# A fused graph-layer kernel on one Trainium2 core: the search loops unrolled, top-8 results kept in place, degree steps spread over blocks, x scaled on GpSimd

**Trace summary.** One profiled execution on the slowest core, in us unless ns is written; L12 is line 12 of the kernel. 1 busy time (PEld: TensorE's weight loads), 2 busy tenths in 40 slices (PEclk: granted clock), 3 DMA queues, 4 the chain that ended last, 5 costly groups with the idle time before them and its releaser, 6 DMA issues.

```text
span 3022.7 us, 27505 instructions
## 1 busy us (share of the span) xinstructions
PE 2717.9 (90%) x9604; PEld 1609.7 (53%) x9604; DVE 2286.4 (76%) x988; ACT 1037.2 (34%) x1272; POOL 812.2 (27%) x702
## 2 busy tenths in 40 slices
PE   0246789999999988889999999999999989999998
PEld 0123334444687765546666666666666644444444
DVE  5888888765688777999898999999998950445334
ACT  0000000000566664455666666666666620000000
POOL 0000000000000000005454544555544515775510
PEclk9867899999999999999999999999999999999999
DMA  9999999887689960013333433333333369998984
GB/s 403 389 389 389 406 410 399 331 302 278 247 331 361 349 243 9 0 49 93 102 116 100 124 98 111 105 111 113 102 115 103 121 262 345 360 365 334 341 333 154
DMA packets 95454, 702.14 MB, mean 232 GB/s; under 512 B 12716, under 2 KB 26076, under 8 KB 61980
## 3 DMA queue, kind: packets, MB, share of 16 engines
q1 hardware_dynamic: 85884, 680.13, 59.9%
q0 software_dynamic: 9504, 21.22, 2.2%
HBM read 692.83 MB, written 8.47 MB: 232 GB/s over the span
## 4 chain that ended last, share of the span: by engine, by line
PE 56%; DVE 7%; DMA 2%; SPq 0%; ACT 0%; issue 0%; POOL 0%; DVEq 0%; ACTq 0%
PE score_ps L1032 23%; PE prod_ps L911 16%; PE prod_ps L1049 10%; PE score_ps L1024 5%; DVE top_at L754 3%; DVE top L750 3%; PE prod_ps L979 2%; DMA late_ring<-adj_tiles 1%; PE score_ps L1092 0%; PE score_ps L1083 0%; DMA whole_ring<-adj_tiles 0%; DMA y_rows<-x_y 0%; SPq L376 0%; PE score_ps L970 0%; DVE lower_ring L694 0%
## 5 line engine op out<-in xcount | busy, mean ns | idle before, releaser
L428 POOL TENSOR_TENSOR lower_quarters<-quarters,upper_piece 128x512 fp32r<-128x512 f32 x416 | 538.8, 1295 | 532.0 <-ACT upper_piece L534 531.0
L911 PE MATMUL prod_ps<-ring,y 128*128 128x512 f32 x1152 | 522.0, 616 | 112.1 <-DMA ring<-adj_tiles 90.9
L634 DVE TENSOR_TENSOR col_acc<-col_acc,ring 128x4096 f32<-128x4096 f32 x112 | 495.6, 4425 | 120.7 <-DMA ring<-adj_tiles 119.9
L911 PE MATMUL prod_ps<-late_ring,y_late 128*128 128x512 f32 x1024 | 443.7, 594 | 3.4 <-DMA late_ring<-adj_tiles 3.4
L911 PEld LDWEIGHTS prod_ps<-ring,y 128*128 128x128 f32 x1152 | 227.0, 198 | 400.3 <-issue 378.5
L1032 PE MATMUL score_ps<-z_h,z_stage_h 128*128 128x512 f32 x1024 | 378.8, 451 | 0.0
L550 ACT COPY scores_odd<-score_ps 128x1024 f32<-128x1024 f32 x256 | 258.9, 1013 | 266.1 <-PE score_ps L1032 236.2
L550 ACT COPY scores_even<-score_ps 128x1024 f32<-128x1024 f32 x256 | 258.8, 1013 | 251.1 <-PE score_ps L1032 235.9
L1032 PE MATMUL score_ps<-z_l,z_stage_h 128*128 128x512 f32 x1024 | 324.4, 398 | 0.0
L911 PEld LDWEIGHTS prod_ps<-late_ring,y_late 128*128 128x128 f32 x1024 | 194.0, 191 | 243.0 <-issue 241.6
L1032 PE MATMUL score_ps<-z_h,z_stage_l 128*128 128x512 f32 x1024 | 320.3, 394 | 0.0
(11 more groups left out here) (118 smaller groups left out, 2415.3 us busy)
## 6 DMA issues: line engine op xcount, KB each, us to landing
ring<-adj_tiles SPq DMA_DIRECT2D x128, 2048.0 KB, 9.7
late_ring<-adj_tiles SPq DMA_DIRECT2D x76, 2048.0 KB, 9.0
whole_ring<-adj_tiles SPq DMA_DIRECT2D x56, 2048.0 KB, 8.5
quarters<-adj_tiles SPq DMA_DIRECT2D x208, 512.0 KB, 4.0
x_y<-x_part SPq DMA_DIRECT2D x12, 512.0 KB, 3.6
y<-x_part SPq DMA_DIRECT2D x1, 4096.0 KB, 14.3
work<-d_row POOLq DMA_DIRECT2D x8, 512.0 KB, 7.9
y_rows<-x_y SPq DMA_DIRECT2D x8, 512.0 KB, 5.4
```

The lines of the kernel that those rows point to most:

```text
L428: nc.gpsimd.tensor_tensor(lower_quarters[:, b, at_c], quarters[:, b, at_c], upper_pieces[i % 4][:, :].bitcast(fp32), ALU.subtract).then_in ...
L634: nc.vector.tensor_tensor(col_acc[:, :], col_acc[:, :], ring_slot(n, h), ALU.add).then_inc(s_summed, 1)
L911: last = nc.tensor.matmul(prod_ps[:, ds((m % 2) * SB + c * BANK, BANK)], stationary(b), moving(b * SB + c * BANK), start=start and b == 0, ...
```

**Timings so far.**

| what | value |
|---|---|
| time, median of 3 (lowest to highest) | 3026.67 us (3024.44 to 3032.18) |
| profiled execution, its own time / span | 3024.51 us / 3022.7 us |
| PE (TensorE) busy | 2717.9 us, 90% |
| DVE (VectorE) busy | 2286.4 us, 76% |
| ACT (ScalarE) busy | 1037.2 us, 34% |
| POOL (GpSimd) busy | 812.2 us, 27% |
| mean of one MAX8 / FIND_INDEX8 (64 each) | 8684 / 8683 ns |
| mean of one upper piece (ACT, 416) / lower piece (POOL, 416) | 623 / 1295 ns |

**Computes.**

```python
def lap_mul(A, x):
    d = 1.0 / jnp.sqrt(jnp.sum(A, axis=-1))
    return d[:, None] * (A @ (d[:, None] * x))
z = leaky_relu(lap_mul(A, x) @ W1 + b1, negative_slope=0.1)
sq = jnp.sum(z * z, axis=-1)
d2 = jnp.maximum(sq[:, None] + sq[None, :] - 2.0 * (z @ z.T), 0.0)
S = jnp.exp(-jnp.sqrt(d2 + 1e-10) / 2.0)
S = jnp.where(ranks_of(-S) < 4, S, 0.0)        # only the four nearest of each row stay
out = lap_mul(S + A, x) @ W2 + b2
x = layernorm(x + out)
```

**Patch.** In the programs of TensorE, ScalarE, VectorE and GpSimd the search loops are written out, so that addresses and semaphore values are constants. MAX8 and FIND_INDEX8 write into `top[:, t]` and `top_at[:, t]`, of which `best` and `near` are views, so the three small copies of each block on VectorE are gone. TensorE takes its stationary block straight from `z_h` and `z_l`, so ScalarE's two staging copies are gone. VectorE's steps for the new degrees, which stood together behind one block, are spread over three. The scaling of x moves from VectorE to GpSimd. ScalarE copies two chunks, and then rounds two pieces, where it took them in turn; TensorE's order is as before, a piece behind each chunk.

```diff
     LAG = PER + 4
     BEHIND = (BLOCKS - LAG) // 2
     PIECES = 8
+    PB = PIECES // HALF
+    PCOLS = SB // PB
     PERIOD = 2 * SUPERS
     EARLY = BLOCKS // (2 * SUPERS)
     LATE = SUPERS - EARLY
...
         gathered = [at(f"gathered{i}", B + i * PER * K * F * WORD, [P, PER * K * F]) for i in range(2)]
         late_ring = at("late_ring", C, [P, 2 * 2 * HCOLS])
         y2_h = at("y2_h", 6 * ROWS, [P, 2, HALF * F], fp32r)
-        upper_pieces = [at("upper_piece0", 6 * ROWS + SB * WORD, [P, BANK], fp32r),
-                        at("upper_piece1", 6 * ROWS + (SB + BANK) * WORD, [P, BANK], fp32r),
-                        at("upper_piece2", E + (HCOLS + 3 * SB + 4 * P) * WORD, [P, BANK], fp32r),
-                        sb("upper_piece3", [P, BANK], fp32r)]
+        upper_pieces = [at(f"upper_piece{i}", (6 * ROWS + SB * WORD if i < 2 else E + (HCOLS + 3 * SB) * WORD)
+                           + i % 2 * PCOLS * WORD, [P, PCOLS], fp32r) for i in range(4)]
+        UP = len(upper_pieces)
 
         y_stage = at("y_stage", 6 * ROWS + SB * WORD, [P, 2, HALF * F])
...
         d1 = sb("d1", [P, BLOCKS])
         d2 = d1
         sq = sb("sq", [P, BLOCKS])
-        best = sb("best", [P, BLOCKS, K])
-        sim = best
-        near = sb("near", [P, BLOCKS, K], u32)
+        top = sb("top", [P, BLOCKS, 8])
+        top_at = sb("top_at", [P, BLOCKS, 8], u32)
+        best = sim = top[:, :, 0:K]
+        near = top_at[:, :, 0:K]
         small = sb("small", [P, 4, PER])
         dist = sb("dist", [P, 2, PER, K])
-        top = sb("top", [P, 2, 8])
-        top_at = sb("top_at", [P, 2, 8], u32)
-        gate = sb("gate", [P, 1])
         stat = sb("stat", [P, 4, PER])
...
 
             def lower_pieces(w):
                 for i in range(PIECES):
-                    b, at_c = i // 2, ds(i % 2 * BANK, BANK)
+                    b, at_c = i // PB, ds(i % PB * PCOLS, PCOLS)
                     pool.wait_ge(s_upiece, w * PIECES + i + 1)
                     nc.gpsimd.tensor_tensor(lower_quarters[:, b, at_c], quarters[:, b, at_c],
-                                            upper_pieces[i % 4][:, :].bitcast(fp32), ALU.subtract
+                                            upper_pieces[i % UP][:, :].bitcast(fp32), ALU.subtract
                                             ).then_inc(s_lpiece, 1)
+
+            def scale_x(g):
+                pool.wait_ge(s_xg, g * 16 + 16)
+                pool.wait_ge(s_deg, g * 3 + 3)
+                v = x_y2[:, :].rearrange("p (b f) -> p b f", f=F)
+                nc.gpsimd.tensor_tensor(v, v, d2[:, g * PER:(g + 1) * PER].unsqueeze(2).to_broadcast([P, PER, F]),
+                                        ALU.mult).then_inc(s_y2, 1)
 
             def lower_y2(gg, h):
                 pool.wait_ge(s_y2h, gg * 2 + h + 1)
                 nc.gpsimd.tensor_tensor(y2_l[:, h, :], y2_now[:, h, :], y2_h[:, h, :].bitcast(fp32),
                                         ALU.subtract).then_inc(s_y2l, 1)
 
+            scale_x(0)
             lower_y2(0, 0)
             lower_y2(0, 1)
-            lower_pieces(0)
-            with pool.Fori(1, EARLY) as gg:
-                with pool.Fori(1, PERIOD) as w:
-                    lower_pieces(w + (gg - 1) * PERIOD)
-                lower_y2(gg, 0)
-                lower_pieces(gg * PERIOD)
-                lower_y2(gg, 1)
-            with pool.Fori((EARLY - 1) * PERIOD + 1, 2 * BEHIND) as w:
+            for w in range(2 * BEHIND):
+                if w > 0 and w % PERIOD == 0:
+                    lower_y2(w // PERIOD, 0)
                 lower_pieces(w)
-
-            pool.wait_ge(s_kept, 2 * BLOCKS)
+                if w > 0 and w % PERIOD == 0:
+                    lower_y2(w // PERIOD, 1)
+                if w % PER == PER - 1:
+                    scale_x(w // PER + 1)
+
+            scale_x(SUPERS - 1)
+            pool.wait_ge(s_at, BLOCKS)
             pool.wait_ge(s_y2st, 16 * SUPERS)
             for g in range(SUPERS):
...
 
             def upper_piece(w, i):
-                if i % 2 == 0:
-                    act.wait_ge(s_quarter[i // 2], w * 16 + 16)
-                if not (isinstance(w, int) and w * PIECES + i < 4):
-                    act.wait_ge(s_piece, w * PIECES + i - 3)
-                nc.scalar.copy(upper_pieces[i % 4][:, :], quarters[:, i // 2, i % 2 * BANK:(i % 2 + 1) * BANK]
+                if i % PB == 0:
+                    act.wait_ge(s_quarter[i // PB], w * 16 + 16)
+                if w * PIECES + i >= UP:
+                    act.wait_ge(s_piece, w * PIECES + i + 1 - UP)
+                nc.scalar.copy(upper_pieces[i % UP][:, :], quarters[:, i // PB, i % PB * PCOLS:(i % PB + 1) * PCOLS]
                                ).then_inc(s_upiece, 1)
 
             def upper_y2(gg, h):
                 act.wait_ge(s_y2now[h], gg * 16 + 16)
                 nc.scalar.copy(y2_h[:, h, :], y2_now[:, h, :]).then_inc(s_y2h, 1)
 
-            def stage_z(t, p):
-                nc.scalar.copy(z_stage_h[:, p, :], z_h[:, ds(t * P, P)].bitcast(fp32))
-                nc.scalar.copy(z_stage_l[:, p, :], z_l[:, ds(t * P, P)].bitcast(fp32)).then_inc(s_zst, 1)
-
-            def search(t, p, first=False, w=None, y2=None, last=False):
-                if not first:
-                    act.wait_ge(s_at, t - 1)
-                for c in range(PER):
-                    act.wait_ge(s_chunk, t * PER + c + 1)
-                    nc.scalar.copy(scores[p][:, c * SB:(c + 1) * SB],
-                                   score_ps[:, (c % 2) * SB:(c % 2 + 1) * SB]).then_inc(s_evac, 1)
-                    if c == 1 and not last:
-                        stage_z(t + 1, 1 - p)
-                    if w is not None and not (last and c >= PIECES - 2):
-                        upper_piece(w + (c + 2) // PIECES, (c + 2) % PIECES)
-                    if y2 is not None and c == PIECES // 2:
-                        upper_y2(*y2)
-
-            def searches(w, y2=None, last=False):
-                for p in range(2):
-                    search(w + LAG + p, p, w=w + p, y2=y2 if p else None, last=last and p == 1)
-
-            def similarities(g):
+            def distance_root(g):
                 act.wait_ge(s_dist, g * 2 + 2)
                 nc.scalar.activation(dist[:, 0], dist[:, 0], ACT.Sqrt).then_inc(s_exp, 1)
+
+            def similarity(g):
                 act.wait_ge(s_exp, g * 2 + 1)
                 nc.scalar.activation(dist[:, 1], dist[:, 0], ACT.Exp, scale=-0.5).then_inc(s_exp, 1)
-                act.wait_ge(s_deg, g * 4 + 2)
+
+            def degree_root(g):
+                act.wait_ge(s_deg, g * 3 + 2)
                 nc.scalar.activation(small[:, 1, :], small[:, 0, :], ACT.Sqrt).then_inc(s_deg_root, 1)
 
-            act.wait_ge(s_zl, SUPERS)
-            act.wait_ge(s_prod_half, 2 * PROD2)
-            stage_z(0, 0)
-            search(0, 0, True)
-            search(1, 1, True)
-            with act.Fori(1, PER // 2 + 1) as q:
-                for p in range(2):
-                    search(q * 2 + p, p)
-            similarities(0)
-            with act.Fori(PER // 2 + 1, LAG // 2) as q:
-                for p in range(2):
-                    search(q * 2 + p, p)
-            upper_y2(0, 0)
-            upper_y2(0, 1)
-            upper_piece(0, 0)
-            upper_piece(0, 1)
-            search(LAG, 0, w=0)
-            search(LAG + 1, 1, w=1)
-
-            with act.Fori(0, EARLY - 1) as n:
-                for g in range(2):
-                    start = n * PERIOD + g * SUPERS
-                    with act.Fori(1, 3) as q:
-                        searches(start + q * 2)
-                    similarities(n * 2 + g + 1)
-                    if g == 0:
-                        searches(start + 6)
-                        searches(start + 8)
-                searches(n * PERIOD + PERIOD - 2, y2=(n + 1, 0))
-                search(n * PERIOD + (PERIOD + LAG), 0, w=n * PERIOD + PERIOD, y2=(n + 1, 1))
-                search(n * PERIOD + (PERIOD + LAG + 1), 1, w=n * PERIOD + (PERIOD + 1))
-            searches(2 * BEHIND - 2, last=True)
-            similarities(SUPERS - 1)
+            def search(t):
+                if t >= 2:
+                    act.wait_ge(s_at, t - 1)
+                w, g = t - LAG, t // PER - 1
+                for q in range(PER // 2):
+                    for c in (2 * q, 2 * q + 1):
+                        act.wait_ge(s_chunk, t * PER + c + 1)
+                        nc.scalar.copy(scores[t % 2][:, c * SB:(c + 1) * SB],
+                                       score_ps[:, c % 2 * SB:(c % 2 + 1) * SB]).then_inc(s_evac, 1)
+                    if w >= 0:
+                        for i in range(w * PIECES + q * PB + PB, w * PIECES + q * PB + 2 * PB):
+                            if i < 2 * BEHIND * PIECES:
+                                upper_piece(i // PIECES, i % PIECES)
+                    if q == 2 and w > 0 and w % PERIOD == PERIOD - 1 and w + 1 < 2 * BEHIND:
```

(151 more changed lines are left out.)

**Predicted.** TensorE was taken to bound the search from block 12 on, VectorE's savings counting only before. 3026.7 us minus 8 gained plus 135 of waits gave about 3154; 3152 us was predicted, 3105 to 3172 to hold 8 times in 10.

**After the run.** The edit cost 4.4% of the run time.

The changed kernel takes 3156.64 us (median of 4, 3156.07 to 3163.32) against 3025.56 us before: ratio 1.0435, 95% interval 1.0413 to 1.0458. It is 131 us slower. The forecast was 3152 us, 3105 to 3172.

What follows compares the result with a forecast made beforehand.

Steps and rivals of the forecast that it cites:

- Where the time would be lost: From block 12 on, each pair's even piece comes one chunk later; TensorE waits about 0.5 to 0.7 us.
- How much: 52 blocks with four pairs: 208 TensorE waits of 0.65 us, about 135 us lost.
- The sum: Whole kernel: 3026.7 us, minus 8 gained, plus 135 lost, about 3154 us.
- The gain ahead of the pieces: First twelve blocks, between VectorE's passes: of 11.1 us, removed copies and degree steps give back about 8.
- What would lie off the path: GpSimd's scaling of x and VectorE's savings from block 12 on would not count in the time.
- The other side: From block 12 on, constant addresses quicken TensorE or ScalarE and GpSimd hand over sooner: about 3015 us; chance of faster 0.12.

**Why the prediction was right: a lead that became one chunk too short.**

From block 12 on TensorE multiplies pieces of A (128 x 512) behind its score chunks; ScalarE rounds a piece to its upper part, GpSimd subtracts that to get the lower part, and TensorE waits for the lower part. The main cause of the 131 us is the place of the rounding in ScalarE's program. The kernel before took 3025.56 us and the kernel with the whole change 3156.64; with all of the change kept but ScalarE's order put back, one piece rounded behind each copy and two chunks ahead of its use, it took 3013.45 us (the kernel before beside it 3023.39).

- **Where the time would be lost.** The prediction said that rounding both pieces of a pair behind the pair's second copy puts the even piece one chunk later, while TensorE wants it at the old place, and that TensorE would wait once in each of 208 pairs. The trace after shows this: TensorE sat idle before a piece's first matmul, for GpSimd's lower part, 207 times and 90.3 us in all, against 3.7 before, and started the even piece 3.04 or 2.95 us after the second copy's start (two pairs of the timeline) in place of 2.41; the odd piece was in time. The same order put into the kernel before, with nothing else changed, made that kernel 5.4% slower; the whole change with its pairs kept, but each rounded one piece further ahead, took 3015.30 us. So neither the rest of the change nor the grouping cost anything; the shortened lead does.
- **How much.** The sum took 0.65 us for each wait, 135 in all. Measured was 0.68, or 141.2 us, and that this is so near is partly luck. The sum put TensorE 0.2 us behind GpSimd's end, from the very first pieces; in the two pairs of the timeline it is 0.16 and 0.07. And it left out that the second matmul then starts 0.31 or 0.34 us behind the first, where 0.23 was usual. The one makes good for most of the other. In the total, 6 us too little loss and 2.4 us too little gain offset each other in part as well. The idle time in TensorE's rows (90.3 us, 0.43 for each pair) is less than the cost, since the count of a wait ends with the first matmul, and since it begins only at the modelled end of the matmul ahead, which lies behind the usual start of the piece: in the kernel before, these two matmuls end at 1705.76 by the model, and the piece's first one starts at 1705.60.

```profile
1705.14 0.62 PE L1032 MATMUL score_ps<-z_h,z_stage_l 128*128 128x512 f32 x2
1705.60 0.39 PE L1049 MATMUL prod_ps<-upper_piece,y_h 128*128 128x512 f32 x1
```

  Whoever wants the cost should take the length of the stretch of the pieces, 1220.1 us against 1078.9, and not the idle column.
- **The gain ahead of the pieces.** Expected were about 8 us, from the time between VectorE's passes (MAX8 and FIND_INDEX8) over the first blocks; it was 10.4 (174.3 us for ten searches, 184.7 before). The term was too small by 2.4 us. The timeline of VectorE after the change, around the degree steps of the first group:

```profile
1297.48 0.17 DVE L755 SCALAR_TENSOR_TENSOR dist<-top,sq 128x32 f32<-128x32 f32 x1
1297.57 8.69 DVE L735 MAX8 top<-scores_even 128x8 f32<-128x8192 f32 x1
1306.18 0.16 DVE L761 TENSOR_SCALAR dist<-dist 128x32 f32<-128x32 f32 x1
1306.29 0.09 DVE L739 MATCH_VALUE_LOAD top_at<-top,scores_even 128x8 f32 x1
1306.37 8.69 DVE L739 FIND_INDEX8 top_at<-top,scores_even 128x8 uint32<-128x8192 f32 x1
1314.97 0.17 DVE L765 TENSOR_REDUCE small<-dist 128x8 f32<-128x32 f32 x1
1315.06 0.17 DVE L766 COPY top<-dist 128x32 f32<-128x32 f32 x1
1315.14 8.69 DVE L735 MAX8 top<-scores_odd 128x8 f32<-128x8192 f32 x1
```

  The same place in the kernel before:

```profile
1311.31 8.69 DVE L754 FIND_INDEX8 top_at<-top,scores_even 128x8 uint32<-128x8192 f32 x1
1320.03 0.17 DVE L756 COPY near<-top_at 128x4 uint32<-128x4 uint32 x1
...
1322.48 0.18 DVE L781 TENSOR_REDUCE small<-dist 128x8 f32<-128x32 f32 x1 [1.84 <-ACT dist L567]
...
1324.00 0.20 DVE L786 RECIPROCAL small<-small 128x8 f32<-128x8 f32 x1 [1.14 <-ACT small L569]
```

  The degree steps now cost about 0.1 us each between two passes, where VectorE before stood idle for 1.84 and 1.14 us while ScalarE took its roots and exponentials. And where the next instruction does not need a pass's result, it now starts 8.60 or 8.61 us after the pass's start (1306.37 to 1314.97, 1297.57 to 1306.18), ahead of the pass's recorded end; in the kernel before, the copy behind the pass started 8.72 us after it (1311.31 to 1320.03). The sum counted 8.68 for each pass, without this overlap. For ten FIND_INDEX8 it is about 0.8 us of the 2.4, an estimate; the rest is time between the passes that shrank more than expected. The Trainium skill's page "Vector Engine (DVE) Microarchitecture Reference", section "Measured stream behaviour on trn2", has 1.0417 ns for each column and about 75 ns for each instruction, for built-in one- and two-source operations back to back; for 8192 columns that is 8.61 us as an estimate, and the 8.60 and 8.61 us of this trace agree.
- **What would lie off the path.** GpSimd's scaling of x and VectorE's later savings were called free of effect. With ScalarE's order put back the pieces took 1078.6 us from first to last start, as in the kernel before (1078.9), though GpSimd scaled x there and VectorE was busy for 929.87 us in place of 977.40 in the same 1060 us: right.
- **The other side.** That constant addresses shorten TensorE's pace, or that ScalarE and GpSimd hand over sooner, would have given about 3015 us. The first is not so: with the order put back, the pieces took the 1078.6 us against 1078.9. Nor did the handover save it: the even piece's lower part ended 2.88 us after the second copy's start (2.90 was reckoned), and TensorE followed 0.16 or 0.07 us later, sooner than the 0.2 reckoned, and still behind the 2.41 at which it wants the piece. The whole change with TensorE's wait split, so that only a piece's third matmul waits for the lower part, took 3056.64 us: with the need about 0.46 us later, 0.21 us for each pair is left. So it is GpSimd's lower part that comes late, and not the rounding itself.

**What to carry to other kernels.**

In a pipeline over several engines, count for each piece of work the time from the producer's issue to the consumer's need; where a rewrite moves the producer behind another instruction, that lead shrinks by everything that now stands ahead of it, and a busy share of 34% on the producer was no protection here. The need came 5.01 us after the start of the copy that the rounding stood behind (2.41 plus a chunk of 2.60, which is 1078.9 us over 415), and copy, rounding, subtraction and handover took 3.04 in the first pair shown: 1.97 us were to spare, and the change took a chunk of 2.60 from it. Grouping cost nothing once the group was issued one piece earlier.

**What was not expected of the hardware.**

GpSimd did the scaling of x (128 x 1024, one operand broadcast) in 1.90 us, against VectorE's 1.23 before, though its subtraction of 128 x 512, half as many elements, takes 1.29. By tile view, after and then before:

```profile
L431 POOL TENSOR_TENSOR x_y<-x_y,d x8: 1895/1904/1905, 1332.9 to 2595.1; 128x1024 f32<-128x1024 f32 x8
```

```profile
L791 DVE TENSOR_TENSOR x_y<-x_y,small x8: 1218/1226/1227, 1324.3 to 2465.1; 128x1024 f32<-128x1024 f32 x8
```

That is 1.55 times as long. The Trainium skill's page "GPSIMD Engine Reference", section "Elementwise — side-by-side cycle accounting", has a two-input add of 2048 elements at 1.96 times VectorE's; this multiplication with a broadcast operand does better, and the measurement decides. The runs do not tell whether that is due to the broadcast or to the size.
